# Routing steps of a mixture-of-experts layer spread over the shared expert's turns

## The edit

Two tiles are transposed in each of turns 1 to 4 and one in turn 5 (before: one a turn up to turn 9), the normalised tiles are made two a turn, and the logits are done in turn 5 (before: turn 9). The places of the transposed tiles change with that. Probabilities are cut from the picks, the split of the gates from the picks, the experts of the tiles from the slots, and these pieces are put in turns 2 to 12; running counts move from turn 10 to 7, the 32 small products from turn 13 to 12. One expert's weights are loaded later, since two of the transposed tiles stand where they go.

```diff
--- before.py
+++ after.py
@@ -71,6 +71,10 @@
 ROUTED = (TOP * BATCH * SEQ + EXPERTS * (P - 1)) // P
 ALL = TILES + ROUTED
 AHEAD = 6
+
+HEADS_AT = {0: (6,), 1: (7, 8), 2: (9, 10), 3: (11, 12), 4: (13, 14), 5: (15,)}
+NORMS_AT = {1: (9, 10), 2: (11, 12), 3: (13, 14), 4: (15,)}
+LOGITS_AT = {1: (0, 1, 2, 6), 2: (3, 4, 5, 7, 8), 3: (9, 10, 11, 12), 4: (13, 14), 5: (15,)}
 GROUPS = 4
 TPG = TILES // GROUPS
 RT = TILES // 2
@@ -402,8 +406,10 @@
         def hT_of(g):
             if g < AHEAD:
                 return hT_first[:, g, :, :, :]
+            if g < 2 * AHEAD:
+                return hT_ring[:, (g + 2) % AHEAD, :, :, :]
             if g < TILES - 2:
-                return hT_ring[:, g % AHEAD, :, :, :]
+                return hT_first[:, g - 2 * AHEAD, :, :, :]
             return hT_pair[:, g % 2, :, :, :]
@@ -463,10 +469,12 @@
                 load_expert(e)
             store_x(0)
             sp.wait_ge(d["up"], AHEAD)
-            for e in range(2):
-                load_expert(e)
-            for q in range(1, GROUPS):
-                store_x(q)
+            load_expert(1)
+            store_x(1)
+            store_x(2)
+            sp.wait_ge(d["up"], TILES - 2)
+            load_expert(0)
+            store_x(3)
             for q in range(GROUPS):
                 sp.wait_ge(x_stored[q], 16)
@@ -689,10 +697,10 @@
             for q in range(GROUPS - 1):
                 rstd_d(q)
-            for t in range(10):
+            for t in range(9):
                 store_h(t)
             rstd_d(GROUPS - 1)
-            for t in range(10, TILES):
+            for t in range(9, TILES):
                 store_h(t)
             pool.wait_ge(d["in_tile"], 1)
@@ -1206,7 +1214,6 @@
             head_t(4)
             head_t(5)
             raw = {}
-            LOGITS = {1: (0, 1, 6), 2: (2, 3, 7), 3: (4, 5, 8), 4: (9, 10)}
             for i in range(ALL):
                 m_t(i)
                 if i == 0:
@@ -1219,8 +1226,10 @@
                         summed_piece(name, BATCH)
                     head_t(AHEAD)
                     continue
-                if i + AHEAD < TILES:
-                    head_t(i + AHEAD)
+                for g in HEADS_AT.get(i, ()):
+                    head_t(g)
+                if i == 7:
+                    running_counts()
                 if i > TILES - 2 and i + 2 < ALL:
                     head_t(i + 2)
                 if i + 1 == TILES:
@@ -1232,11 +1241,9 @@
                 elif i + 1 < ALL:
                     raw[i + 1] = raw_of(i + 1)
                     up_x(i + 1, raw[i + 1])
-                for t in LOGITS.get(i, (i + AHEAD,) if i + AHEAD < TILES else ()):
+                for t in LOGITS_AT.get(i, ()):
                     logits(t)
-                if i == 10:
-                    running_counts()
-                if i == 13:
+                if i == 12:
                     slots()
                 if i == TILES - 2:
                     head_t(i + 2)
@@ -1409,8 +1416,8 @@
             def hT_hi_d(g):
                 act.wait_ge(d["hT_ps"], g + 1)
-                if AHEAD <= g < TILES - 2:
-                    after(act, d["up"], g - AHEAD + 1 if g >= 2 * AHEAD else 0)
+                if 2 * AHEAD <= g < TILES - 2:
+                    act.wait_ge(d["up"], g - 2 * AHEAD + 1)
                 if g >= TILES:
                     act.wait_ge(d["up"], g - 1)
                 if g >= TILES:
@@ -1490,8 +1497,12 @@
                     nc.scalar.copy(oT[:, 1, 0, :, :], ps[:, 5, :].rearrange("p (k n) -> p k n", k=KB)).then_inc(c["oT_hi"], 1)
                     hT_hi_d(AHEAD)
                     continue
-                if i + AHEAD < TILES:
-                    hT_hi_d(i + AHEAD)
+                if i == 3:
+                    exps_d(0)
+                if i == 6:
+                    exps_d(1)
+                for g in HEADS_AT.get(i, ()):
+                    hT_hi_d(g)
                 if i > TILES - 2 and i + 2 < ALL:
                     hT_hi_d(i + 2)
                 if i > TILES:
@@ -1500,10 +1511,6 @@
                     act.wait_ge(d["inv"], 1)
                 if i + 1 < ALL:
                     silu_d(i + 1)
-                if i == 3:
-                    exps_d(0)
-                if i == 9:
-                    exps_d(1)
                 if i == TILES - 2:
                     hT_hi_d(i + 2)
             scale_rows(ALL - 1)
@@ -1858,8 +1865,7 @@
                 chd.link(nc.vector.tensor_reduce(gs[:, 0, :], gl[:, 0, :, :], AX.X, ALU.max))
                 nc.vector.tensor_tensor(gl[:, 1, :, :], gl[:, 0, :, :], per_expert(gs[:, 0, :], RT), ALU.subtract).then_inc(d["shifted"], 1)
-            def router_picks(q):
-                tiles = slice(RT * q, RT * (q + 1))
+            def router_probs(q):
                 dve.wait_ge(d["ex"], q + 1)
                 chd.link(nc.vector.tensor_reduce(gs[:, 1, :], gl[:, 2, :, :], AX.X, ALU.add))
                 chd.link(nc.vector.reciprocal(gs[:, 2, :], gs[:, 1, :]))
@@ -1867,6 +1873,9 @@
                 for t in range(RT):
                     chd.mark(nc.vector.max(gl[:, 4, t, :], gl[:, 3, t, :]))
                 chd.wait(chd.n)
+
+            def router_picks(q):
+                tiles = slice(RT * q, RT * (q + 1))
                 for t in range(RT):
                     chd.mark(nc.vector.max_index(gi[:, t, :], gl[:, 4, t, :], gl[:, 3, t, :]))
                 chd.wait(chd.n)
@@ -1877,8 +1886,10 @@
                 chd.wait(chd.n)
                 if q:
                     nc.vector.tensor_tensor(picks[:, :, :], chosen[:, 0, :, :], chosen[:, 1, :, :], ALU.add).then_inc(d["picks"], 1)
-                    chd.link(nc.vector.tensor_copy(gate_hi[:, :, :], gate[:, :, :]))
-                    chd.link(nc.vector.tensor_tensor(gate_lo[:, :, :], gate[:, :, :], gate_hi[:, :, :], ALU.subtract))
+
+            def gates_of_picks():
+                chd.link(nc.vector.tensor_copy(gate_hi[:, :, :], gate[:, :, :]))
+                chd.link(nc.vector.tensor_tensor(gate_lo[:, :, :], gate[:, :, :], gate_hi[:, :, :], ALU.subtract))
             H = TILES // 2
@@ -1905,13 +1916,15 @@
                 chd.link(nc.vector.tensor_reduce(tiles_of[:, 1, :], flat, AX.X, ALU.add))
                 chd.link(nc.vector.tensor_tensor(tiles_of[:, 2, :], tiles_of[:, 1, :], tiles_of[:, 0, :], ALU.subtract))
-            def slots_of_picks():
+            def experts_of_tiles():
                 n = EXPERTS - 1
                 here = iota_f[:, 0:COLS].rearrange("p (s o) -> p s o", o=1).broadcast_to([P, COLS, n])
                 end = tiles_of[:, 1, 0:n].rearrange("p (o e) -> p o e", o=1).broadcast_to([P, COLS, n])
                 chd.link(nc.vector.tensor_tensor(ends[:, :, 0:n], here, end, ALU.is_ge))
                 chd.link(nc.vector.tensor_reduce(ids_f[:, 0, :], ends[:, :, 0:n], AX.X, ALU.add))
                 nc.vector.tensor_copy(expert_of[:, :], ids_f[:, 0, :]).then_inc(d["experts"], 1)
+
+            def slots_of_picks():
                 chd.link(nc.vector.tensor_tensor(slot_at[:, :, :], ps[:, 7, 2 * P:3 * P].rearrange("p (t e) -> p t e", t=TILES), before[:, 0, H - 1:H - 1 + TILES, :], ALU.add))
                 base = tiles_of[:, 2, :].rearrange("p (o e) -> p o e", o=1).broadcast_to([P, TILES, EXPERTS])
                 chd.link(nc.vector.scalar_tensor_tensor(out=slot_at[:, :, :], in0=base, scalar=float(P), in1=slot_at[:, :, :], op0=ALU.mult, op1=ALU.add))
@@ -1926,7 +1939,7 @@
                 chd.link(nc.vector.tensor_copy(lane_tile[:, :, :], slot_i[:, 1:3, :]))
             def tiles_of_picks():
-                dve.wait_ge(d["up"], 2 * AHEAD)
+                dve.wait_ge(d["up"], AHEAD + 4)
                 here = iota_f[:, 0:COLS].rearrange("p (o s) -> p o s", o=1).broadcast_to([P, TOP * TILES, COLS])
                 own = lane_tile[:, 1, :].rearrange("p (n o) -> p n o", o=1).broadcast_to([P, TOP * TILES, COLS])
                 nc.vector.tensor_tensor(in_tile[:, :, 0, :], here, own, ALU.is_equal).then_inc(d["in_tile"], 1)
@@ -1951,6 +1964,7 @@
             def slot_table():
                 dve.wait_ge(d["inv"], 1)
+                dve.wait_ge(d["experts"], 1)
                 chd.mark(nc.vector.tensor_copy(ids_f[:, 0, :], ps[:, 7, 0:COLS]))
                 chd.mark(nc.vector.tensor_copy(gates[:, :], ps[:, 7, COLS:2 * COLS]))
                 chd.wait(chd.n)
@@ -1987,37 +2001,44 @@
                     summed_read("wo1", BATCH)
                     hT_lo_d(AHEAD)
                     h_d(8)
+                    dve.wait_ge(sum_read, sum_turn("wo1", BATCH) + 1)
+                    stats_group(3)
                     continue
-                if i + AHEAD < TILES:
-                    hT_lo_d(i + AHEAD)
-                if i + 8 < TILES:
-                    h_d(i + 8)
-                if i == 2:
-                    stats_group(3)
-                if i == 4:
+                for g in HEADS_AT.get(i, ()):
+                    hT_lo_d(g)
+                for g in NORMS_AT.get(i, ()):
```

(31 more changed lines are left out.)

## The computation

```python
def _L0_ffn_ref(x, gate_w, w1, w2, w3, ws1, ws2, ws3):     # x is LayerNorm(x)
    xf = x.reshape(-1, 512)
    scores = softmax(xf @ gate_w.T)                         # 8 experts
    weights, idx = top_k(scores, 2)
    h = einsum('td,eid->eti', xf, w1)
    g = silu(h) * einsum('td,eid->eti', xf, w3)
    eo = einsum('eti,edi->etd', g, w2)
    comb = einsum('tke,tk->te', one_hot(idx, 8), weights)
    y = einsum('etd,te->td', eo, comb)
    z = silu(xf @ ws1.T) * (xf @ ws3.T) @ ws2.T             # the shared expert
    return y + z                                            # added to the residual
```

## The kernel as it stood

| | before |
|---|---|
| median of 3 runs (lowest, highest) | 1463.16 us (1463.11, 1467.15) |
| profiled execution: its time, its span | 1463.24 us, 1461.2 us |
| TensorE busy | 1401.7 us, 96% of the span |
| VectorE, ScalarE, GpSimd busy | 669.5, 553.2, 498.4 us |
| mean granted TensorE clock | 0.988 |
| chain that ended last, by engine | PE 86%, DVE 7%, ACT 3% |
| VectorE, second half: probabilities and picks | 1166.52 to 1170.60 us |
| VectorE, bases of the slots | 1173.23 to 1176.45 us |
| VectorE, slots of the picks (after the tiles' experts) | 1177.85 to 1180.19 us |
| store of a normalised tile, issue to landing | 2.3 / 3.8 / 9.2 us (least, median, most) |

### Its profile

One profiled execution on the slowest core, in us unless ns is written; L12 is line 12 of the kernel. 1 busy time (PEld: TensorE's weight loads), 2 busy tenths in 40 slices (PEclk: granted clock), 3 DMA queues, 4 the chain that ended last, 5 costly groups with the idle time before them and its releaser, 6 DMA issues.

```text
span 1461.2 us, 23234 instructions
## 1 busy us (share of the span) xinstructions
PE 1401.7 (96%) x8216; PEld 1069.0 (73%) x8216; DVE 669.5 (46%) x1916; ACT 553.2 (38%) x1104; POOL 498.4 (34%) x485
## 2 busy tenths in 40 slices
PE   8999999999999999999999999999889979999995
PEld 6888888888888888888877877777668865444442
DVE  5788864333332333334566666665665561000000
ACT  4444441111111111111267777777772303333331
POOL 4554450202021120204275454554251023444442
PEclk9999999999999999999999999999999989999998
DMA  6000021101010100101000000000107413555543
GB/s 245 2 0 0 0 87 44 44 1 44 0 44 1 43 10 33 44 0 47 10 18 20 20 20 20 2 20 5 45 30 320 169 44 94 89 88 90 89 88 41
DMA packets 20528, 73.38 MB, mean 50 GB/s; under 512 B 2320, under 2 KB 3344, under 8 KB 18000
## 3 DMA queue, kind: packets, MB, share of 16 engines
q0 software_dynamic: 10176, 25.17, 8.8%
q1 hardware_dynamic: 10256, 46.93, 8.7%
HBM read 52.95 MB, written 19.14 MB: 49 GB/s over the span
## 4 chain that ended last, share of the span: by engine, by line
PE 86%; DVE 7%; ACT 3%; issue 2%; DMA 1%; POOL 1%; DVEq 0%; POOLq 0%; ACTq 0%
PE ps L738 18%; PE ps L740 18%; PE ps L739 18%; PE ps L1134 10%; PE ps L986 5%; PE ps L1171 4%; PE ps L978 2%; PE ps L1010 2%; DVE den L1595 2%; PE ps L1095 2%; ACT cols L1402 1%; PE ps L1115 1%; ACT cols L1390 1%; PE ps L1144 1%; PE ps L1004 1%
## 5 line engine op out<-in xcount | busy, mean ns | idle before, releaser
L738 PE MATMUL ps<-feat,wsplit 128*128 128x512 f32 (+1 forms) x672 | 247.1, 368 | 3.1 <-PE ps L740 2.1
L740 PE MATMUL ps<-feat,wsplit 128*128 128x512 f32 (+1 forms) x672 | 244.5, 364 | 0.0
L739 PE MATMUL ps<-feat,wsplit 128*128 128x512 f32 (+1 forms) x672 | 244.5, 364 | 0.0
L1254 ACT ACTIVATE sg<-ps 128x512 f32<-128x512 f32 x64 | 38.3, 598 | 369.4 <-PE ps L740 369.4
L1780 DVE CUSTOM_DVE_ANT_0 cols<-ps,msk 128x256 f32<-128x256 f32 (+1 forms) x512 | 148.9, 353 | 54.0 <-PE ps L978 33.7
L507 POOL CAST wsplit<-wraw 128x3072 fp32r<-128x3072 f32 x9 | 24.8, 2754 | 399.3 <-PEq L926 386.9
L1515 DVE TENSOR_TENSOR m_f<-ps,sg 128x512 f32<-128x512 f32 x64 | 44.2, 691 | 245.6 <-ACT sg L1254 245.6
L738 PEld LDWEIGHTS ps<-feat,wsplit 128*128 128x128 f32 x672 | 126.7, 189 | 26.4 <-issue 6.6
L1134 PE MATMUL ps<-rawx,hT_x 128*128 x312 | 143.7, 603 | 1.4 <-issue 1.0
L1390 ACT COPY cols<-ps 128x512 f32<-128x512 f32 x192 | 112.3, 585 | 76.9 <-PE ps L986 76.8
L740 PEld LDWEIGHTS ps<-feat,wsplit 128*128 128x128 f32 x672 | 126.7, 189 | 19.9
(11 more groups left out here) (266 smaller groups left out, 2767.8 us busy)
## 6 DMA issues: line engine op xcount, KB each, us to landing
wraw<-weights SPq DMA_DIRECT2D x11, 1536.0 KB, 6.4
rawx<-weights SPq DMA_DIRECT2D x8, 1536.0 KB, 13.5
ctx_raw<-ctx_t SPq DMA_DIRECT2D x8, 512.0 KB, 4.5
h_rows<-hd POOLq DMA_DIRECT2D x16, 256.0 KB, 3.8
out<-acc SPq DMA_DIRECT2D x4, 1024.0 KB, 4.4
qkv_raw<-weights SPq DMA_DIRECT2D x6, 512.0 KB, 7.1
acc<-x SPq DMA_DIRECT2D x1, 3072.0 KB, 17.9
acc<-x SPq DMA_DIRECT2D x2, 512.0 KB, 6.9
```

The lines of the kernel that those rows point to most:

```text
L738: nc.tensor.matmul(out_, w_hi, m_hi, start=first, stop=False)
L739: nc.tensor.matmul(out_, w_lo, m_hi, start=False, stop=False)
L740: return nc.tensor.matmul(out_, w_hi, m_lo, start=False, stop=last)
```

## Measured

About level: a run takes 0.45% less time than it did.

| | before | after |
|---|---|---|
| median (lowest, highest) | 1463.95 us of 8 runs (1462.67, 1467.15) | 1458.01 us of 8 runs (1456.69, 1459.25) |
| ratio, 95% interval | | 0.9955 (0.9945 to 0.9966) |
| profiled execution: its time, its span | 1463.24 us, 1461.2 us | 1459.25 us, 1457.3 us |

The change makes the kernel 0.45% faster, 5.9 us. The profiled execution after is the slowest of its eight; it also has a fall of the clock before the shared turns (1072 to 1080 us, 1.7 us lost), which came and went from profile to profile whatever the kernel. So the shared turns are compared by themselves, from m of one tile to m of another.

The account below looks back on a forecast made before the run. The prediction took TensorE as the bound while its operands are ready, held up late by routing's vector work. Waits 4.5, clock 5 and early loss -1 gave 8.5 us, 1463.2 to 1454.7; it predicted 1455 us, between 1449 and 1462.

Parts of the forecast that it names:

- Late waits: Shared expert's turns from 9 on: TensorE waits 9 us for routing's vector work; spreading it brings 4.5 us back.
- Late clock: After the late waits: the lower granted clock loses 5.8 us; most comes back, 5 us in the sum.
- Early turns: Turns 1 and 2: about 1 us lost as a turn's second normalised tile waits for a store among expert loads.
- the term of 1 us: Turns 1 and 2: the loss of about 1 us to waits for stores, taken off the gain.
- The wait for m that was feared: Turns 1 to 4: stores land in 9 us, m waits some 3 us each (12 us), about 1467 us; slower: 0.07.
- The sum: Whole kernel: 4.5 us of waits plus 5 of clock less 1 early, 8.5 us gained, 1463.2 to 1454.7.
- 2.2 us for each of these masks: Turns 9 and 10: masks of 2.2 us each beside GpSimd's products, with TensorE waiting 1 us in each turn.

## Looking back

### Why the time fell by 5.9 us and not by the 8.5 forecast

The main cause of the measured gain is that the routing's vector work no longer holds TensorE up in the late turns, and the main cause of its being smaller than forecast is TensorE's clock in the early ones. With m the product that VectorE makes of up and silu, one a tile: from m of tile 6 to m of tile 15 the kernel takes 16.4 us less (5.2 us of it work that was moved ahead), from m of tile 1 to m of tile 6 it takes 10.2 us more (about: the same 5.2 us, 3.4 us of clock, 1.2 us of waiting).

- **Late waits: right.** The forecast was that of 9 us of waiting 4.5 are left, 2 us in turn 6, 0.5 in turn 7 and 1 each in turns 9 and 10. Measured were 4.1 us: 2.0, 0.2, none in turn 9 and 1.9 in turn 10. That the spreading is the cause is shown by its reversal: with the second half's routing put back in its old turns, the early transposes and logits kept, TensorE waited 12.7 us instead of 5.3, m of tile 6 to m of tile 15 took 56.7 us instead of 48.5, and the kernel took 1469.07 us, 0.44% more than the kernel before on the same chip.
- **Late clock: it came back, but only half by the reason given.** The forecast took the whole late loss, 5.8 us, for the price of the long wait, and expected about 5 back, since shorter waits would bring no fall. 6.8 us were lost before and none after, with no wait longer than 2.0 us. But before, a fall of 3.4 us stood behind the wait of 4.5 us, and a second of 3.4 us began 3.4 us after the clock had risen again, within the 32 small products that make the table. The change keeps these products, and no fall came with them; with the routing put back in its old turns a wait of 4.5 us was followed by 1.7 us of loss, and the 32 products by none. So that the second fall went was not in the forecast's reasoning, and its cause stays open, as does what sets the length of the first.
- **Early turns: the step that failed.** The forecast took off 1 us in turns 1 and 2, for m waiting for a store among expert loads. VectorE did wait 9.5 us for stores, but TensorE did not wait for m there; it waited 1.2 us, for the normalised tile 8, which stands in VectorE's program behind a sum and a low part. What the forecast left out is the clock: packing four or five tiles' logits into each of turns 1 to 3 (before: three) made longer runs of small matmuls, and in or behind these runs the granted clock fell to the lower of its two levels, 1.2 GHz. That cost 6.8 us after against 3.4 before. So the term of 1 us measured 4.6 us: 3.4 of clock and 1.2 of wait. The wait for m that was feared is there, but hidden: m of tile 2 was done 0.1 us after TensorE, slowed by the fall, had ended its work before it. Where the logits stood between the steps of the product and the clock did not fall, TensorE waited 1.05 us for that m, and 3.5 us where half of the logits' work was left out.
- **The sum.** Late 4.7 and 6.8, early -3.4 and -1.2, make 6.9 us; the trace shows 6.2 and the medians 5.9. The forecast had 4.5, 5 and -1. With the early term alone put right it would have been 4.5 + 5 - 4.6 = 4.9 us, so part of its nearness is luck: it took 3.6 us too little off early and put 1.8 us too little on for the late clock.

That the runs of logits bring the early falls was shown by taking them apart. With the logits put between the steps of the up and gate product there was no fall in these turns, though the same loads ran beside them (a DMA share of 1.02 in the stretch at 1124 us, 1.01 with the falls); with a third buffer, which took most of the waits for stores away and left the runs, falls of 5.1 us stayed; with both edits the kernel took 1452.19 us beside 1458.43 for the change on the same chip, and 44.2 us instead of 51.2 from m of tile 1 to m of tile 6. A long run makes a fall likely and not certain: with the third buffer one run of 32 matmuls had none. The logits between the steps alone gained nothing by the ratios (0.9956 against 0.9955) and 3.3 us in the profile, as TensorE then waited 7.8 us instead of 5.3 in all. Which part of this is the order of the logits and which the two buffers was not taken apart further, and the waits do not account for all of it. The page "TensorE: Matmul & The Clock Gate" of the Trainium skill says, in its section "What's actually happening", that "the default state is throttled, and activity releases the throttle". The trace agrees only in part: the clock did fall, but in a stretch of 8 us in which TensorE is shown busy for 8.00 the granted clock was 0.61, so being shown busy did not keep it up. What it is in a run of small matmuls that lets the clock fall, no run here shows.

The lane masks show why turn 10 still waits. Two take 4.83 us, 1.5 and 3.36, where GpSimd multiplies beside them, and one with GpSimd at rest takes 1.22 us, in the timeline of VectorE:

```profile
1176.01 4.83 DVE L1963 TENSOR_TENSOR lanes<-iota_f,lane_tile 128x1024 fp32r<-128x1024 f32 x2
...
1183.92 1.22 DVE L1963 TENSOR_TENSOR lanes<-iota_f,lane_tile 128x1024 fp32r<-128x1024 f32 x1
```

and of GpSimd:

```profile
1176.44 3.32 POOL L710 TENSOR_TENSOR in_tile<-in_tile,gate_lo 128x1280 fp32r<-128x1280 f32 x1
```

The Trainium skill's page "SBUF — State Buffer", section "SBUF: two separate sides", calls the port pair that the two engines share an exclusive lock, held for a whole instruction; the trace agrees, with a mask of 3.36 us that starts at 1177.49 us, within a GpSimd product of 3.32 us (1176.44 to 1179.76 us), while turn 9's mask, which started 0.17 us ahead of such a product, took 1.22 us. The forecast had 2.2 us for each of these masks, the mean of a short and a long one.

### What to carry to other kernels

Work that is moved to make room elsewhere must be priced where it lands: count what it adds to that stretch, and what it does to the clock of the engine there, not only the wait that it leaves. Small matmuls are better strewn between large ones than packed into a run, where the order allows it (here 6.2 us, with a third buffer), and their operands must then be ready that much earlier: with two buffers, and some logits ahead of their low parts, the ratios show no gain. A step of a side chain fits beside a turn only if it is shorter than that turn, so shortening the turns and spreading the chain belong together: the early transposes and logits without the spreading were 0.44% slower than the kernel before. The spreading without them was not run.

### What the runs showed of the hardware that was not expected

- The granted clock fell within or behind runs of 32 and 40 logits matmuls (16 columns each) with TensorE shown busy as it fell, nine times of nine in the three profiles that have the change's early turns unaltered (6.8, 6.9 and 6.9 us lost in 1108 to 1148 us), twice of three with a third buffer, and never in the two profiles with the logits between larger products. Runs of 24 in the kernel before were followed by a fall twice and once not, runs of 16 and 20, with half of the logits' work left out, by none.
- At the lower level, products that follow each other every 0.23 us did so every 0.43 us.
- The fall behind a wait of 4.5 us cost 3.4 us in one kernel and 1.7 us in another; one of 3.5 us was followed by 1.7 us, and waits of up to 2.0 us in the changed kernel's late turns by none.
- 32 products of 120 columns in a row held a fall of 3.4 us in the kernel before and none in the changed kernel or with the routing put back.
